# A decoder layer's opening: first loads asked for in the setup block, memsets moved, three convolution buffers, weights laid out by projection

## What was changed

The first rows and four heads' weights are requested in the first block, the weights by ScalarE; the large memsets of VectorE move behind the first normalisation and GpSimd's masks behind its first root; final-stage constants and `X1` are loaded later. `z` and `sg` get three buffers, and in the opening the combination of a head moves from tick 11 to tick 15 of its schedule. The weights are stored projection by projection, so that a partition's run is a whole projection (512 float32) where it was one 128-float piece of each of one to two projections. SyncE issues the opening's beta broadcast ahead of the fifth head's weights, as before; the first four are now ScalarE's.

```diff
--- before.py
+++ after.py
@@ -84,11 +84,14 @@
 
 
 PIECES = 6
+NZ = 3
 TAPS_AT, CONV_AT, GATE_AT, COMBINE_AT = 4, 6, 9, 11
 MOMENTS_AT, ROOT_AT, NORMED_AT = 20, 21, 22
 TURN_AT = NH * PIECES + 5
 BETA_AT = TURN_AT + 2
 LAST_TICK = (NH - 1) * PIECES + COMBINE_AT + 3
+TOGETHER_AT = CONV_AT + PIECES + TAPS - 1
+ALONE_TICKS = (NH - 1) * PIECES + TOGETHER_AT + 3
 
 
 TICKS_PER_CHUNK = 7
@@ -302,8 +305,8 @@
         self.kbq = sb("kbq", [P, 2, NG, NH, TS * 2])
         self.U = sb("U", [P, 2, NG, NH, TS])
         self.A = sb("A", [P, 2, NG, NH, TS])
-        self.wt = [sb(f"wt{s}", [P, KT, NPROJ, P]) for s in range(2)]
-        self.sg = sb("sg", [P, 2, 3, P])
+        self.wt = [sb(f"wt{s}", [P, NPROJ, KT, P]) for s in range(2)]
+        self.sg = sb("sg", [P, NZ, 3, P])
         self.cols = sb("cols_s", [P, 5, KT])
         self.mask = sb("mask_s", [P, NST])
         assert (NWIN - 1) % 2 == 1
@@ -381,7 +384,7 @@
         bbc = sb("bbc", [P, NH, P])
         beta_rows = nc.dram_tensor("beta_rows", (NWIN, NH, P), F32, kind="Internal").ap()
         wo_s = sb("wo_s", [P, HID])
-        z = sb("z", [P, 2, 3, P])
+        z = sb("z", [P, NZ, 3, P])
         Sk = sb("Sk", [P, 4, 4, DK])
         mL8 = sb("mL8", [P, 256])
         mL16 = sb("mL16", [P, 2, 256])
...
@@ -490,46 +495,36 @@
             return mL16[:].rearrange("p a b -> p (a b)")
 
 
+        first_wbufs = wt + [view(t, 0, [KT * P, WA + 1], [P, KT], [1, P]) for t in (EO, OG)]
+
         with nc.Block() as block:
             @block.sync
             def _(sp):
+                sp.dma_start(xt[:], x[0:P, :]).then_inc(x_in, 16)
                 sp.dma_start(chan_s[:], chan).then_inc(loaded, 16)
                 sp.dma_start(wb_s[:], wb).then_inc(loaded, 16)
                 sp.dma_start(bb_s[:], bb).then_inc(loaded, 16)
-                sp.dma_start(ln_s[:], lnwb).then_inc(loaded, 16)
                 sp.dma_start(flag_s[:], flag.partition_broadcast(P)).then_inc(loaded, 16)
-                sp.dma_start(X1[:], x[SEQ - TOK:, :].rearrange("(s p) d -> p s d", p=P)).then_inc(loaded, 16)
-                sp.dma_start(sh.cols[:], cols_in).then_inc(loaded, 16)
-                sp.dma_start(sh.mask[:], mask_in).then_inc(loaded, 16)
-                sp.wait_ge(loaded, 16 * 8)
+
+            @block.scalar
+            def _(act):
+                for h, buf in enumerate(first_wbufs):
+                    act.dma_start(buf[:, 0:WQ], wall[h][:, 0:WQ]).then_inc(w_full[h], 16)
+                    act.dma_start(buf[:, WA:WA + 1], wall[h][:, WA:WA + 1]).then_inc(wag_full[h], 16)
 
             @block.vector
             def _(dve):
-                nc.vector.memset(ST[:], 0.0)
-                nc.vector.memset(D[:], 1.0)
-                nc.vector.memset(stage[:], 0.0)
-                nc.vector.memset(F[:], 1.0)
+                nc.vector.memset(neg_half[:], -0.5)
                 nc.vector.memset(xnT[:], 0.0)
-                nc.vector.memset(SS[:], 1.0)
-                nc.vector.memset(Sk[:], 0.0)
                 nc.vector.memset(mean_w[:], 1.0 / DK)
-                nc.vector.memset(neg_half[:], -0.5)
 
             @block.gpsimd
             def _(pool):
                 chain = Chain(consts, pool)
-                chain.link(nc.gpsimd.memset(RR[:], 1.0))
                 chain.link(nc.gpsimd.memset(ident[:], 0.0))
                 chain.link(nc.gpsimd.affine_select(ident[:], ident[:], pattern=[[-1, P]], compare_op=ALU.not_equal,
                                                    fill=1.0, base=0, channel_multiplier=1))
-
-                for mask, m in ((mask8, 8), (mask16, 16), (mask32, 32)):
-                    n = P // m
-                    chain.link(nc.gpsimd.memset(mask[:], 1.0))
-                    chain.link(nc.gpsimd.affine_select(mask[:], mask[:], pattern=[[-m, n]], compare_op=ALU.is_ge,
-                                                       fill=0.0, base=0, channel_multiplier=1))
-                    chain.link(nc.gpsimd.affine_select(mask[:], mask[:], pattern=[[m, n]], compare_op=ALU.is_ge,
-                                                       fill=0.0, base=m - 1, channel_multiplier=-1))
+                nc.gpsimd.memset(RR[:], 1.0)
 
         def slab(block, w):
 
@@ -546,7 +541,7 @@
             j0, nj = convs[0], len(convs)
             last_piece = PIECES - 1 if full(w + 1) else PIECES - 2
 
-            wbufs = wt if scan else wt + [view(t, 0, [(WA + 1) * P, KT], [P, WA + 1], [1, P]) for t in (EO, OG)]
+            wbufs = wt if scan else first_wbufs
             qkvbs = [qkvb[:], yacc[:]]
             ags = [ag[:]] if scan else [ag[:], work[:, 0, :]]
             NBUF, NBANK, NAG = len(wbufs), len(qkvbs), len(ags)
@@ -589,14 +584,14 @@
                     x1_rows(len(products) - 1)
 
             def alone(project):
-                for t in range(LAST_TICK):
+                for t in range(ALONE_TICKS):
                     project(t)
 
             @block.sync
             def _(sp):
                 def load(n, h, qw):
-                    sp.dma_start(wbufs[n % NBUF][:, :, taken_first(qw), :], wall[h][:, :, taken_first(qw), :]).then_inc(w_full[n % NBUF], 16)
-                    sp.dma_start(wbufs[n % NBUF][:, :, taken_last(qw), :], wall[h][:, :, taken_last(qw), :]).then_inc(wag_full[n % NBUF], 16)
+                    sp.dma_start(wbufs[n % NBUF][:, taken_first(qw)], wall[h][:, taken_first(qw)]).then_inc(w_full[n % NBUF], 16)
+                    sp.dma_start(wbufs[n % NBUF][:, taken_last(qw)], wall[h][:, taken_last(qw)]).then_inc(wag_full[n % NBUF], 16)
 
                 def spread_betas(win):
 
@@ -608,8 +603,6 @@
                     sp.dma_start(bbc[:], beta_rows[win].partition_broadcast(P)).then_inc(beta_in, 16)
 
                 rows = lambda win: x[win * P:(win + 1) * P, :]
-                if not scan:
-                    sp.dma_start(xt[:], rows(0)).then_inc(x_in, 16)
                 def rows_to_memory(G, first=0, last=NCK):
 
                     sp.wait_ge(work_by["A"], ring.count(("diag", G, 0)))
@@ -703,16 +696,16 @@
                     nothing = lambda *_: None
                     in_slots(scan_slot, nothing, nothing, nothing, project)
                 else:
-                    for n in range(NH):
-                        if n == NBUF:
-                            spread_betas(0)
-                        if n >= NBUF:
-
-                            sp.wait_ge(ag_full, H0 + n - NBUF + 1)
+                    spread_betas(0)
+                    for n in range(NBUF, NH):
+                        sp.wait_ge(ag_full, H0 + n - NBUF + 1)
                         load(n, n, QN)
                     for n in range(NH, NH + 2):
                         sp.wait_ge(ag_full, H0 + n - NBUF + 1)
                         load(n, n - NH, width(w + 2))
+                    sp.dma_start(sh.cols[:], cols_in).then_inc(later_loaded, 16)
+                    sp.dma_start(sh.mask[:], mask_in).then_inc(later_loaded, 16)
+                    sp.dma_start(ln_s[:], lnwb).then_inc(later_loaded, 16)
                     rows_to_memory(0, 0, 1)
                     pack_rows(0, range(CH), 0, 1)
                     spread_rows(0)
@@ -720,6 +713,8 @@
                     rows_to_memory(0, 1, NCK)
                     pack_rows(0, range(CH), 1, NCK)
                     spread_rows(1)
+                    sp.dma_start(X1[:], x[SEQ - TOK:, :].rearrange("(s p) d -> p s d", p=P)).then_inc(later_loaded, 16)
+                    sp.wait_ge(later_loaded, 16 * 4)
                 if not more:
                     sp.wait_ge(ctx_loaded, 16 * 7)
                     sp.wait_ge(wq_loaded, 16)
@@ -775,7 +770,7 @@
                     first = 0 if j < 3 else HALO
                     out = raw(h, j, 0, P + HALO) if j < 3 else ags[h % NAG][:, (j - 4) * P:(j - 3) * P]
                     for k in range(KT):
-                        last = mm(out, wbufs[h % NBUF][:, k, wgt, :], xnT[:, k, first:], start=(k == 0), stop=(k == KT - 1))
+                        last = mm(out, wbufs[h % NBUF][:, wgt, k, :], xnT[:, k, first:], start=(k == 0), stop=(k == KT - 1))
                     if j == VALUE:
                         last.then_inc(qkvb_full, 1)
                     elif j == last_piece:
@@ -1026,8 +1021,10 @@
                     in_slots(scan_slot, output, wo_head, lambda i: None, project, early=more)
                 else:
                     normed_transposed(1, 0)
+                    pe.wait_ge(loaded, 16 * 4)
                     betas(1, 0)
                     alone(project)
+                    pe.wait_ge(zeroed, 1)
                     make(("diag", 0, 0), None)
 
             @block.scalar
@@ -1041,12 +1038,12 @@
 
                 def head(h):
 
-                    s = h % 2
+                    s = (H0 + h) % NZ
                     act.wait_ge(qkvb_full, H0 + h + 1)
-                    if H0 + h >= 2:
-
-                        act.wait_ge(heads_ready, H0 + h - 1)
-                        act.wait_ge(values_ready, H0 + h - 1)
```

(44 more changed lines are left out.)

## What the kernel has to compute

```python
q = silu(_dconv_causal(x @ Wq, cqw, cqb))          # causal convolution over 4 rows, per channel
k = silu(_dconv_causal(x @ Wk, ckw, ckb))
v = silu(_dconv_causal(x @ Wv, cvw, cvb))
a = sigmoid(x @ Wa + ba)                           # decay, per channel
beta = sigmoid(x @ Wb + bb)                        # per head
# per row t: err = S k - v ; S = a * S - (beta * err) k^T ; o = S q
o = layernorm(o) * sigmoid(x @ Wg)
return o @ Wo
```

## Where the time went without the edit

| | |
|---|---|
| time before, median of 2 | 1139.55 us (1131.15 to 1147.94) |
| the profiled execution | 1140.46 us, span 1138.3 us on core 2, the slowest (cores 1119.1 to 1138.3) |
| mean granted clock of TensorE, dies 0 and 1 | 0.842, 0.850 |
| busy share: TensorE, VectorE, GpSimd, ScalarE | 77%, 63%, 48%, 26% |
| DMA | 98,002 packets, 81,661 of them under 2 KB, 130.85 MB, mean 115 GB/s |
| queue 10 (issued by ScalarE) | 49,568 packets, 54.57 MB, 18.9% of 16 engines |
| 15 to 45 us of the span | DMA share 0.90 at 247 GB/s, granted clock 0.94 |
| 45 to 80 us | DMA share 0.82 at 233 GB/s, granted clock 1.00 |
| issues in the opening | 0.39 to 0.47 us each for the small inputs, 0.61 to 0.67 for the first four of weights (from 15.30 us), 1.08 to 1.85 for the next four |
| projections of the opening | heads 6 to 15 start 3.05 us apart, the last ends at 78.4 us |
| ScalarE's wait for a buffer of `z` there | 5.5 us, once, for GpSimd's `U` |
| GpSimd's wait for `gs` before the first chunk | 19.0 us, to 107.46 us |
| 200 to 400 us | DMA share 0.60 at 127 to 128 GB/s, granted clock 0.76 to 0.78 |

### Its profile

How to read it: one execution, slowest core, us unless ns; L and a number is a source line. 1 busy time by engine, 2 the same in 40 slices (tenths; PEclk the granted TensorE clock), 3 DMA queues, 4 the chain that set the end, 5 groups by cost and what they waited for, 6 DMA issues and landing times. The chain is left out here.

```text
span 1138.3 us, 17050 instructions; the slowest of 8 cores (1119.1 to 1138.3 us)
## 1 busy us (share of the span) xinstructions
PE 878.8 (77%) x5844; PEld 759.6 (67%) x5844; DVE 716.6 (63%) x2247; ACT 293.8 (26%) x770; POOL 549.4 (48%) x887
## 2 busy tenths in 40 slices
PE   3783468788888888678868786659898889488897
PEld 3772468676787888577758775546787777346683
DVE  3671578796677588768798878755656657413221
ACT  1341123232242234214232321203222322102210
POOL 1243476576456467746666465544648655100000
PEclk9996597885887799879898877659969999589899
DMA  5865475574485666355464530565011211429000
GB/s 149 241 190 106 69 138 98 116 150 76 124 157 126 142 167 159 83 154 149 119 144 145 140 107 22 98 232 120 23 57 51 58 42 42 148 63 373 1 1 18
DMA packets 98002, 130.85 MB, mean 115 GB/s; under 512 B 14013, under 2 KB 81661, under 8 KB 96253
## 3 DMA queue, kind: packets, MB, share of 16 engines
q1 hardware_dynamic: 48349, 75.20, 25.4%
q10 hardware_dynamic: 49568, 54.57, 18.9%
HBM read 127.60 MB, written 2.36 MB: 114 GB/s over the span
## 5 line engine op out<-in xcount | busy, mean ns | idle before, releaser
L1552 DVE TENSOR_TENSOR tmp<-gs,ec 128x240 f32<-128x240 f32 (+7 forms) x480 | 121.4, 253 | 78.8 <-POOL gs L1308 65.8
L1308 POOL TENSOR_TENSOR gs<-gs,D 128x560 f32<-128x560 f32 (+1 forms) x64 | 121.3, 1896 | 74.5 <-DMA gs<-packed_rows 74.5
L1555 DVE TENSOR_TENSOR ec<-ec,tmp 128x240 f32<-128x240 f32 (+7 forms) x480 | 128.5, 268 | 16.5
L1352 POOL TENSOR_TENSOR mL<-mL,mask 128x128 f32<-128x128 f32 (+2 forms) x71 | 54.2, 767 | 142.1 <-ACT mL L1182 142.0
L1233 POOL TENSOR_TENSOR D<-D,A 128x32 f32<-128x32 f32 (+6 forms) x224 | 98.8, 441 | 15.1
L778 PE MATMUL qkvb<-xnT,wt 128*128 128x131 f32 x576 | 89.6, 315 | 15.1 <-DVE z L1425 11.4
L778 PE MATMUL ag<-xnT,wt 128*128 128x128 f32 x672 | 100.9, 304 | 0.0
L778 PEld LDWEIGHTS ag<-xnT,wt 128*128 128x128 f32 x672 | 94.7, 218 | 3.0 <-issue 1.2
L778 PEld LDWEIGHTS qkvb<-xnT,wt 128*128 128x128 f32 x576 | 84.1, 226 | 18.4 <-issue 13.4
L778 PE MATMUL yacc<-xnT,wt 128*128 128x131 f32 x576 | 90.0, 313 | 3.7 <-DVE z L1425 3.5
L778 PEld LDWEIGHTS yacc<-xnT,wt 128*128 128x128 f32 x576 | 83.8, 223 | 7.3 <-issue 6.4
(11 more groups left out here) (227 smaller groups left out, 1767.0 us busy)
## 6 DMA issues: line engine op xcount, KB each, us to landing
wt<-in_wall ACTq DMA_DIRECT2D x32, 768.0 KB, 6.3
wt<-in_wall ACTq DMA_DIRECT2D x46, 512.0 KB, 6.2
gs<-packed_rows SPq DMA_DIRECT2D x32, 576.0 KB, 5.0
gs<-packed_rows SPq DMA_DIRECT2D x32, 280.0 KB, 6.5
Wgu<-in_wgu SPq DMA_DIRECT2D x2, 2816.0 KB, 22.1
wt<-in_wall SPq DMA_DIRECT2D x10, 512.0 KB, 5.7
bbc<-beta_rows SPq DMA_DIRECT2D x4, 1024.0 KB, 7.7
wt<-in_wall ACTq DMA_DIRECT2D x14, 256.0 KB, 5.4
```

The costliest lines, as they stand in the source:

```text
L1308: nc.gpsimd.tensor_tensor(g, g, view(D, N % 2 * ROWS, [1, n], [0, qw]), ALU.mult).then_inc(dg_ready, 1)
L1352: nc.gpsimd.tensor_tensor(dst, dst, own, ALU.mult).then_inc(masked, 1)
L1552: chain.link(tt(tm, view(gs, N % NSLOT * 2 * ROWS + QW * ROW_AT[t], [QW * ROW(t), NH], [1, wd]), view(ec, e0, [QW * CH, NH], [0, wd]), ALU ...
L1555: ins = tt(rest, rest, tm, ALU.subtract)
```

## A guess before measuring

Two stretches were to decide: the opening, with TensorE projecting a head every 3.05 us after a late start, and the scan, its engine work unchanged. Gains of 15 and 4 us, 19 off 1139.55, gave 1120 us, range 1105 to 1134.

## Timing with the edit

Run time went down by 3.1%.

| | before | after |
|---|---|---|
| median, us | 1140.17 (10 runs, 1130.96 to 1177.35) | 1102.51 (11 runs, 1100.06 to 1119.13) |
| ratio after to before | | 0.9692, 95% interval 0.9657 to 0.9726 |
| profiled execution, us | 1140.46 | 1114.44 |

3.1% faster, 35 us of 1139.55 by the ratio. Runs in which the cores of one die were granted a lower clock than those of the other, as can happen to any kernel, are left out of the ratios.

What follows compares the result with a forecast made beforehand.

Steps and rivals of the forecast that it cites:

- the engines do the same work: In the scan, TensorE, VectorE and GpSimd were said to do the same work as before; no gain was counted for it.
- The 4 us for the layout in the scan: In the scan, longer weight runs should shorten queue 10's time and help the rows of gs: 4 us, an estimate.
- The layout does pay at the issue: Setup block: five issues on SyncE at about 0.43 us, eight on ScalarE at 0.45 (0.6 before), ending near 4.9 us.
- The first product: Opening: moments begin about 6.5 us sooner and the 3.45 us weight wait goes; first product near 11.6, not 21.2: 9.5 us.
- The stall behind the betas: Opening: an earlier beta broadcast and the third buffer remove TensorE's 4.7 us stand and 1.9 us in two heads: 6.6 us.
- 3.05 us a head: In the opening, before the scan, TensorE should project a head every 3.05 us.
- The 1.0 us: Opening: GpSimd does two heads instead of one behind the first decays, which gives 1.0 us back.
- The feared side: Long weight packets delay gs rows at 13 waits by over 2.5 us each, 33 together, and the opening's clock falls: 1160 us.

## Looking back

### Why the direction was right and the gain nearly twice the forecast

The forecast was 1120 us, a gain of 19: 15 in the opening and 4 in the scan. It gave 0.64 to a change within 2% and 0.33 to more than 2% faster, which is what came. Measured were 1102.5 us, just under the low end of the forecast range of 1105, and a gain of 35 by the ratio (31.6 us by the start of the last chunk: 17.4 in the opening, 14.2 in the scan). So most of what the forecast lacked is in the scan.

**The main cause, which the forecast gave no term: the third buffer of the convolution, in the scan.** Added alone to the old kernel it took 1.9% off the time, and the new kernel without it is 1.6% slower. The forecast said that in the scan the engines do the same work, and looked at busy time alone. The work is the same; what changes is what a queue stands behind. ScalarE took up a head only when VectorE and GpSimd were done with the head two before, and GpSimd makes that head's `U` behind its product of `gs`. Before, core 2, how long ScalarE stood for that `U` after 100 us: total, times, longest (40.5 to 52.4 us over the cores, and none after the change):
```profile
ACT z L1051 <- POOL U L1246: 44.7, 12, 14.5
```
A wait of ScalarE also holds back what stands behind it on the same queue. Before, core 2, its timeline at the longest one:
```profile
120.47 0.62 ACT L1189 ACTIVATE kC<-kT 128x512 f32<-128x512 f32 x1
135.56 0.46 ACT L1051 ACTIVATE z<-qkvb,chan_s 128x128 f32<-128x128 f32 x1 [14.48 <-POOL U L1246]
135.61 0.55 ACTq L1070 DMA_DIRECT2D wt<-in_wall  x1
...
136.26 0.28 ACT L1182 ACTIVATE stage<-work 128x128 f32<-128x128 f32 x1
...
136.43 0.36 ACT L1059 ACTIVATE A<-ag,chan_s 128x128 f32<-128x128 f32 x1
136.90 0.38 ACT L1182 ACTIVATE UTs<-work 128x256 f32<-128x256 f32 x1
```
After, core 2, the same place:
```profile
105.20 0.62 ACT L1186 ACTIVATE kC<-kT 128x512 f32<-128x512 f32 x1
105.72 0.79 ACT L1048 ACTIVATE z<-qkvb,chan_s 128x128 f32<-128x128 f32 x2
106.68 0.28 ACT L1179 ACTIVATE stage<-work 128x128 f32<-128x128 f32 x1 [0.16 <-PE work L900]
```
`stage`, which stood until 136.26 us behind a head that could not begin, follows `kC` at once. `stage` is the start of the way by memory (`raw_rows`, `packed_rows`, `gs`) to the next group's chunks. With nothing but the third buffer in the scan added to the kernel before, one such way can be followed to its end. Before, core 2, timeline:
```profile
313.73 0.46 ACT L1051 ACTIVATE z<-qkvb,chan_s 128x128 f32<-128x128 f32 x1 [4.66 <-POOL U L1246]
...
314.77 0.28 ACT L1182 ACTIVATE stage<-work 128x128 f32<-128x128 f32 x1
...
315.07 0.53 SPq L620 DMA_DIRECT2D raw_rows<-stage  x1
...
322.82 4.36 SPq L633 DMA_DIRECT2D packed_rows<-raw_rows  x7
...
325.15 1.37 POOL L1308 TENSOR_TENSOR gs<-gs,D 128x560 f32<-128x560 f32 x1 [1.91 <-DMA gs<-packed_rows]
...
346.74 1.36 POOL L1308 TENSOR_TENSOR gs<-gs,D 128x560 f32<-128x560 f32 x1 [9.02 <-DMA gs<-packed_rows]
...
348.13 0.27 DVE L1552 TENSOR_TENSOR tmp<-gs,ec 128x112 f32<-128x112 f32 x1 [7.09 <-POOL gs L1308]
```
With the third buffer, core 2:
```profile
305.85 1.15 ACT L1053 ACTIVATE z<-qkvb,chan_s 128x128 f32<-128x128 f32 x3
306.88 0.28 ACT L1184 ACTIVATE stage<-work 128x128 f32<-128x128 f32 x1
...
307.19 0.53 SPq L621 DMA_DIRECT2D raw_rows<-stage  x1
...
310.30 4.23 SPq L634 DMA_DIRECT2D packed_rows<-raw_rows  x7
...
318.06 1.41 POOL L1310 TENSOR_TENSOR gs<-gs,D 128x560 f32<-128x560 f32 x1
...
335.20 1.37 POOL L1310 TENSOR_TENSOR gs<-gs,D 128x560 f32<-128x560 f32 x1 [4.21 <-DMA gs<-packed_rows]
...
336.60 0.27 DVE L1554 TENSOR_TENSOR tmp<-gs,ec 128x112 f32<-128x112 f32 x1 [2.42 <-POOL gs L1310]
```
The rows leave 7.9 us earlier and VectorE, whose steps make up a chunk, waits 2.42 us for them instead of 7.09; the chunk starts 11.5 us earlier. Not all of that was won here: the chunk ahead of it (325.15 and 318.06) was 7.1 us earlier already, so this passage adds 4.4 us, about the 4.66 that ScalarE no longer stood. The rows also spent less time in memory (SyncE waited 1.6 us for the raw rows and 3.0 for the packed ones, before 6.6 and 12.4); why is not shown. Alone on the old kernel that buffer took 1.9% off the time (ratio 0.9808, 0.9747 to 0.987) and 12.5 us off the first 32 chunks. Taken from the new one, by its waits in the scan alone, it made these chunks 15.6 us longer and the ratio 0.9849 instead of 0.9692.

**The 4 us for the layout in the scan: the faster transfer it rested on is not there.** Weights of longer runs were to shorten their queue's time and so the waits for `gs`. Over the whole span the weights' queue moves 239 GB/s while busy after and 254 before, although the kernel's packets went from 98,002 to 48,850. Between 200 and 400 us, in the scan, all DMA together moved 219 to 230 GB/s while busy in the three kernels with the old layout and 215 to 227 in the five with the new (medians over the cores). In the opening it is otherwise: between 30 and 60 us 267 to 274 with the old layout, 288 to 303 with the new. The Trainium skill, DMA: Bandwidth & Descriptors, Specifications, puts the smallest transfer for line rate at 512 B. The old layout's runs were already at or above that, with 1,101 bytes to a packet of the weights' queue on average (3,749 after). The scan agrees with that: nothing was gained above it. The opening does not: about a tenth was. Which engine asks for the opening's first weights changed as well, from SyncE to ScalarE, and no run changes that alone. The Trainium skill, DMA: Bandwidth & Descriptors, Issuing engines are not separate DMA queues, has it that both end on the same 16 DMA engines and that only the time to issue is saved.

With the third buffer and the old setup, old and new layout took 360.4 and 358.2 us for the first 32 chunks; with the new setup 366.9 and 359.5, where GpSimd's waits for `gs` were longer too (72.7 to 84.0 us over the cores against 53.7 to 65.0). With nothing but the new layout on the old kernel, the first 32 chunks were as long as before (373.2 against 372.9), but the only one of its runs that may be compared took 1132.1 us, against 1150.0 to 1160.2 for the kernel before in the same rounds. The size of 4 us may thus be right for a reason that was not shown; the marks leave up to 7 us open, and that single run more.

**The layout does pay at the issue, which the forecast had.** A weight request in the setup was estimated at 0.45 us, and the block's end at 4.9; on core 2 the eight took 0.40 to 1.25 us and ended at 6.64 us, on core 3 0.41 to 0.80 and 5.38. With the old layout in the new kernel they took 0.64 to 3.12 us on core 2, the setup block ended at 10.15 us, the first product came 3.7 us later there and the first chunk 5.9 us later by the medians.

**The first product: 6.75 us earlier, where 9.5 were forecast.** Three things took the rest. The rows could be used only at 5.95 us, not at the forecast's 4.9: rows and weights were asked for together, and the last weight request ended only at 5.38. Then ScalarE copied the transposed rows at 11.02, 1.54 us behind the end of the transposes, where before it was 0.04. Two things filled that time side by side: a table load of 1.28 us, which before ran while ScalarE waited and now began at 9.56, and the small inputs, whose loads before had landed within the setup block; the last of them, `flag_s`, was in only at 11.02 (on five of the eight cores ScalarE stood 0.18 to 0.68 us for it behind the table load). Without the one the other would have held it nearly as long. The Trainium skill, ScalarE: Activation LUTs, What ACT_TABLE_LOAD costs, measures the load at about 1283 ns, as here. Last, of the 3.45 us of waiting before the first product 0.54 stayed, now for ScalarE's `betaT`. With the old setup under the other changes the first chunk came 9.3 us later and the kernel took 10 us more, by the ratios.

**The stall behind the betas: gone, as forecast.** Before, the betas' broadcast was asked for only at 24.70 us, behind eight weight requests; the second buffer of `z` was not free, and TensorE stood 4.72 us ahead of the fourth head. The forecast took 6.6 us for this and for two slower heads behind it. After, the fourth head starts 10.32 us after the first product, not 15.75, and the sixth 16.67, not 23.82. One slow head was not the betas' doing: from the fifth to the sixth it is 3.65 us in both kernels, with TensorE waiting 0.80 us for VectorE's `z`, as VectorE normalises the next rows there.

**A gain in the opening that the forecast did not have.** The forecast took 3.05 us a head for TensorE's own pace. It was VectorE's, which adds a head's taps to `z`, waits for ScalarE's `sg` of that head and makes `kT` and `kbq` before it takes up the next. Before, core 2, then after, core 3, timelines late in the opening:
```profile
75.79 0.29 DVE L1439 SCALAR_TENSOR_TENSOR kT<-z,sg 128x128 f32<-128x128 f32 x1 [0.48 <-ACT sg L1074]
...
76.11 0.43 DVE L1445 TENSOR_TENSOR kbq<-kT,bbc 128x128 f32<-128x128 f32 x1
76.47 1.89 DVE L1425 SCALAR_TENSOR_TENSOR z<-qkvb,chan_s,z 128x128 f32<-128x128 f32 x6
```
```profile
55.39 1.97 PE L773 MATMUL qkvb<-xnT,EO 128*128 128x131 f32 x16
57.20 1.05 PE L773 MATMUL ag<-xnT,EO 128*128 128x128 f32 x8
58.09 1.97 PE L773 MATMUL yacc<-xnT,OG 128*128 128x131 f32 x16
```
0.48 idle, 0.29, 0.43 and 1.89 us make 3.09 per head, a little of it overlapped. With a third buffer and the combination four ticks later the sigmoid is ready when VectorE comes to it, and TensorE sets the pace at 2.70; the granted clock was 1.00 in both stretches. Two buffers and the old tick in the new kernel brought back 3.05 us and a first chunk 6.7 us later.

**The sum of the opening.** On the two slowest cores the first chunk came 15.8 us earlier: 6.75 by the first product, 10.7 between it and the end of the last head (57.2 us before, 46.5 after), and 1.7 lost behind that, as GpSimd waited 20.7 us for the first rows of `gs` instead of 19.0. The 1.0 us that the forecast took off for a second head on GpSimd is not there: from the last product to the end of its `U` it is 10.1 us in both. So the opening's 15.8 us (17.4 by the medians) against a forecast of 15 hide misses of opposite sign, and that the sum came out near is luck.

**The feared side did not come.** For 1160 us, rows of `gs` were to be held up by longer weight packets at each of 13 waits, and the granted clock was to fall in the denser opening. The clock between 15 and 45 us was 1.00 on core 3, where before it was 0.94 on core 2. GpSimd's waits for the rows went from 74.5 us in 13 to 58.7 us in 9 on the two slowest cores, and from a median of 74.3 to one of 60.0 over all eight.

### What to carry to other kernels

An idle time on an engine that is not the bottleneck can still be the cause of one that is: read what stands behind it in the same queue, and where that leads. Before costing a buffer, look in the waits for an engine that waits for its consumers to free one, by its whole total (44.7 us here), and not only at the stage that the largest part of a diff touches. A pace per item that repeats to the hundredth is to be checked against every engine's sum, its small idle times included, before it is put down to the busiest one.

### What the runs showed of the hardware that was not expected

Issuing a load can take much longer than 0.4 us behind others, and more so when its runs are short: the eight weight requests of the setup held ScalarE's queue for 9.3 us with the old layout (runs of 128 or 256 floats), one of them 3.12 us, and for 5.8 us with the new (512 or 1,024 floats), on the same core 2. A block that ends with such issues ends late for every engine.

The gain in rate from longer runs depended on the stretch: 267 to 274 against 288 to 303 GB/s while busy in the opening, where weights load without a break, and none in the scan (219 to 230 against 215 to 227).
